# W11 and x11 of the first pair loaded in the places of T2 and S3, the sums of W blocks on VectorE, T2 resident for all pairs

**Trace summary.** How to read it: one execution, slowest core, us unless ns; L and a number is a source line. 1 busy time by engine, 2 the same in 40 slices (tenths; PEclk the granted TensorE clock), 3 DMA queues, 4 the chain that set the end, 5 groups by cost and what they waited for, 6 DMA issues and landing times. The chain is left out here.

```text
span 2232.6 us, 24897 instructions
## 1 busy us (share of the span) xinstructions
PE 2027.0 (91%) x8682; PEld 1623.7 (73%) x8682; DVE 1247.6 (56%) x1632; ACT 686.6 (31%) x1035; POOL 478.1 (21%) x307
## 2 busy tenths in 40 slices
PE   7788979999999999999999999998888888888945
PEld 6566857887777888888888888786776776777733
DVE  3484558644368736458736458634555545555443
ACT  3322323332235333234333234432222213212210
POOL 4564234110021211012201012000222222222224
PEclk9889989999999999999999999999999999998956
DMA  6676558555466745356745356622555554555547
GB/s 219 232 254 234 197 182 264 179 184 171 159 202 200 235 130 189 124 197 219 236 129 185 131 196 219 211 71 76 174 190 183 188 190 168 188 191 171 194 132 268
DMA packets 194050, 416.57 MB, mean 187 GB/s; under 512 B 26564, under 2 KB 27588, under 8 KB 193798
## 3 DMA queue, kind: packets, MB, share of 16 engines
q1 hardware_dynamic: 147846, 322.68, 44.9%
q10 hardware_dynamic: 46080, 92.30, 10.9%
HBM read 322.61 MB, written 92.27 MB: 186 GB/s over the span
## 5 line engine op out<-in xcount | busy, mean ns | idle before, releaser
L1481 PE MATMUL bank<-xop,wsp 128*128 128x512 f32 x1792 | 716.6, 400 | 52.8 <-DVE xop L1063 38.5
L1482 PE MATMUL bank<-xop,wsp 128*128 128x512 f32 x1792 | 706.8, 394 | 0.0
L1483 PE MATMUL bank<-xop,wsp 128*128 128x512 f32 x1792 | 705.2, 394 | 0.0
L1481 PEld LDWEIGHTS bank<-xop,wsp 128*128 128x128 f32 x1792 | 341.3, 190 | 142.0 <-DVE xop L1063 43.6
L1482 PEld LDWEIGHTS bank<-xop,wsp 128*128 128x128 f32 x1792 | 341.5, 191 | 75.0 <-issue 3.8
L1483 PEld LDWEIGHTS bank<-xop,wsp 128*128 128x128 f32 x1792 | 341.1, 190 | 73.7
L1063 DVE TENSOR_TENSOR wsp<-wraw,wsp 128x1024 fp32r<-128x1024 f32 x216 | 288.1, 1334 | 166.0 <-ACT wsp L771 165.7
L771 ACT ACTIVATE wsp<-wraw 128x1024 fp32r<-128x1024 f32 x216 | 227.9, 1055 | 304.8 <-PE bank L1483 266.4
L765 POOL TENSOR_TENSOR r_h<-r_h,r_x 128x512 f32<-128x512 f32 x128 | 167.0, 1305 | 620.5 <-DMA r_h<-h_dram 620.5
L1519 PE MATMUL bank<-h_sp,wu 128*128 128x512 f32 x512 | 215.6, 421 | 13.6 <-DVE h_sp L1063 13.6
L1145 DVE TENSOR_TENSOR sums<-sums,stage 128x1024 f32<-128x1024 f32 x116 | 164.0, 1414 | 93.5 <-ACT stage L857 93.5
(11 more groups left out here) (154 smaller groups left out, 2073.5 us busy)
## 6 DMA issues: line engine op xcount, KB each, us to landing
xraw<-in_x SPq DMA_DIRECT2D x264, 256.0 KB, 4.2
wraw<-in_w SPq DMA_DIRECT2D x131, 512.0 KB, 3.8
wraw<-t_dram SPq DMA_DIRECT2D x104, 512.0 KB, 3.5
h_dram<-stage ACTq DMA_DIRECT2D x128, 256.0 KB, 4.0
hraw<-h_dram SPq DMA_DIRECT2D x128, 256.0 KB, 3.7
r_x<-in_x SPq DMA_DIRECT2D x128, 256.0 KB, 4.1
r_h<-h_dram SPq DMA_DIRECT2D x128, 256.0 KB, 3.4
out<-o_st ACTq DMA_DIRECT2D x128, 256.0 KB, 3.5
```

The lines of the kernel that those rows point to most:

```text
L1481: pe.matmul(ps, wsp[:, slot, 0, f], x_hi(i), start=(k == 0), stop=False)
L1482: pe.matmul(ps, wsp[:, slot, 0, f], x_lo(i), start=False, stop=False)
L1483: last = pe.matmul(ps, wsp[:, slot, 1, f], x_hi(i), start=False, stop=(k == HT - 1))
```

**Timings so far.**

| | us |
|---|---|
| median of three runs | 2245.46 (2236.41 to 2247.35) |
| profiled execution | 2234.41 |
| its span | 2232.6 |
| TensorE (matmul) busy | 2027.0 (91%) |
| VectorE busy | 1247.6 (56%) |
| ScalarE busy | 686.6 (31%) |
| GpSimd busy | 478.1 (21%) |

**Reference program.**

```python
# x: (8, 512, 2048); _L0_cond_ref is called with adapter_ids = itok_B_6_15
def _L0_cond_ref(x, adapter_ids, base_weight, base_bias, lora_A_w, lora_B_w):
    result = jnp.einsum('bsd,od->bso', x, base_weight) + base_bias
    A = lora_A_w[adapter_ids]
    Bw = lora_B_w[adapter_ids]
    h = jnp.einsum('bsd,brd->bsr', x, A)
    lora_out = jnp.einsum('bsr,bor->bso', h, Bw)
    result = result + lora_out
...
def _L0_ffn_ref(hidden_states, ...):   # on the result of _L0_cond_ref
    query = hidden_states @ Wq.T
    rq = query @ Wr.T
    rk = aux_keys @ Wr.T
    router_scores = jnp.einsum('bsr,nr->bsn', rq, rk) / np.sqrt(RDIM) + log_rel
    top_scores, top_idx = jax.lax.top_k(router_scores, K)
    sel_keys = aux_keys[top_idx]
    attn = jnp.einsum('bsd,bskd->bsk', query, sel_keys) / np.sqrt(BOT) + log_rel[top_idx]
    w = jax.nn.softmax(attn, axis=-1)
    aux_out = jnp.einsum('bsk,bskh->bsh', w, aux_values[top_idx])
    aux_out = aux_out @ Wvd.T @ Wvu.T
    u = _uncertainty(hidden_states, Wu1, bu1, Wu2, bu2)
    u_norm = jnp.clip((u - TAU_LOW) / (TAU_HIGH - TAU_LOW), 0.0, 1.0)
    gate = jax.nn.sigmoid(gate_w1 * u_norm + gate_bias)
    gate = jnp.where(gate < EARLY_EXIT, 0.0, gate)
    return hidden_states + gate[..., None] * aux_out
...
x = x + _L0_ffn_ref(_L0_cond_ref(...), ...)
```

**Patch.** In the first pair W11 is loaded into t_res, where T1 and later T2 are made, and the split for M1 reads it there; x11 is loaded into v_t, where S3 is made, and isn't read a second time. The second blocks for T1 and T2 come through wraw, by a timetable (T1_AT, T2_AT). VectorE makes the sums of W blocks instead of GpSimd. T4's loads and sums run at tiles 18 to 25 instead of 16 to 23, T1's second making at 37 to 44 instead of 36 to 43. T2 is no longer stored or loaded: t_res holds it for M6 of all pairs. What used t_res's place from the second pair on (values, keys, factors) moves to the last pair, by the same steps.

```diff
@@ -77,8 +77,8 @@
 
     h_dram = nc.dram_tensor("h_dram", (NB, KT, P, S), f32, kind="Internal").ap()
     s2_dram = nc.dram_tensor("s2_dram", (HT, P, S), f32, kind="Internal").ap()
-    t_dram = nc.dram_tensor("t_dram", (4, HT, P, WT), f32, kind="Internal").ap()
-    T1, T2, T3, T4 = range(4)
+    t_dram = nc.dram_tensor("t_dram", (3, HT, P, WT), f32, kind="Internal").ap()
+    T1, T3, T4 = range(3)
...
-        T1_AT, T2_AT, T4_AT, T3_AT, T1B_AT = -1, HT, 2 * HT, 3 * HT - 3, 5 * HT - 4
-        entries = []
+
+        T1_AT = dict(zip((1, 2, 3, 4, 5, 6, 9, 11), range(HT)))
+        T2_AT = dict(zip((8, 10, 12, 13, 14, 15, 16, 17), range(HT)))
+        T4_AT = {18 + o: o for o in range(HT)}
+        T3_AT = {M7 * HT - 3 + o: o for o in range(HT)}
+        T1B_AT = {M5 * HT - 3 + o: o for o in range(HT)}
+
+
+        entries = [(g, 1, "t1", o) for g, o in T1_AT.items()] + [(g, 1, "t2", o) for g, o in T2_AT.items()] \
+            + [(g, 1, "t4", o) for g, o in T4_AT.items()]
         for g in range(TILES):
             p, q, o = tile_of(g)
-            when = g - 2
-            if p == 0 and q == M6:
-                entries.append((T4_AT + o, 1, "t4", g))
+            if q == M6 or (p == 0 and q == M1):
                 continue
-            if p == 0 and q == M2:
-                entries.append((T2_AT + o, 1, "t2", g))
-            if p == 0 and q == M7:
-                when = T3_AT + o
-            if p == 0 and q == M5:
-                when = T1B_AT + o
-            entries.append((when, 0, "tile", g))
+            early = p == 0 and q in (M7, M5)
+            entries.append((g - 3 if early else g - 2, 0, "tile", g))
         second = [("wu", j) for j in range(6)] + [("wq", 0), ("wu", 6), ("wu", 7), ("wvu", 0), ("wvu", 1)]
         entries += [(TILES - HT + i, 2, kind, j) for i, (kind, j) in enumerate(second)]
         entries.sort(key=lambda e: (e[0], e[1], e[3]))
...
-        x_entries = [("x11", 0, k) for k in range(HT)]
-        for k in range(HT):
-            x_entries += [("a11", 0, k), ("a21", 0, k)] + ([("x12", 0, k)] if k < 4 else [])
-        x_entries += [("x12", 0, k) for k in range(4, HT)]
+            order = [(g, 0, "t1", i) for g, i in T1_AT.items()] + [(g, 1, "t2", i) for g, i in T2_AT.items()] \
+                + [(g, 2, "t4", i) for g, i in T4_AT.items()] + [(g, 3, "t3", i) for g, i in T3_AT.items()] \
+                + [(g, 4, "t1b", i) for g, i in T1B_AT.items()]
+            return [e[2:4] for e in sorted(order)].index((what, o)) + 1
+
+
+        x_entries = [("x12", 0, k) for k in range(4)] + [("a21", 0, k) for k in range(6)] \
+            + [("x12", 0, 4), ("x12", 0, 5), ("a21", 0, 6), ("x12", 0, 6), ("x12", 0, 7), ("a21", 0, 7)]
+        FIRST_X = (("x12", 1), ("a21", 0), ("a21", 1), ("a21", 3), ("x12", 4), ("x12", 4), ("x12", 6), ("a21", 7))
...
-        VALUES_AT = {PAIR + M6 * HT + i: i for i in range(KT)}
+        LAST = (NPAIR - 1) * PAIR
+        VALUES_AT = {LAST + M7 * HT + i: i for i in range(KT)}
...
                     if old == "tile":
                         p, q, o = tile_of(og)
                         sp.wait_ge(wl_ready, og + 1)
-                        if p == 0 and q == M1:
-                            sp.wait_ge(t_ready, t_count("t1", o))
                         if p == 0 and q in (M7, M5):
                             wait_stored(sp, "tile", og)
-                    elif old == "t2":
-                        sp.wait_ge(t_ready, t_count("t2", og % HT))
+                    elif old in ("t1", "t2"):
+                        sp.wait_ge(t_ready, t_count(old, og))
...
                     sp.dma_start(into, w[KT, :, g * WT:(g + 1) * WT]).then_inc(done, 16)
+                elif kind == "t1":
+                    sp.dma_start(into, w[HT + g, :, 0:WT]).then_inc(done, 16)
+                elif kind == "t2":
+                    sp.dma_start(into, w[HT + g, :, WT:2 * WT]).then_inc(done, 16)
+                elif kind == "t4":
+                    sp.dma_start(into, w[g, :, WT:2 * WT]).then_inc(done, 16)
...
-                        which = {M6: T2, M7: T3, M4: T4, M5: T1}[q]
                         if p == 0:
-                            wait_stored(sp, "t4", M6 * HT + o)
-                        elif which == T2:
-                            sp.wait_ge(t2_out, 16 * HT)
+                            wait_stored(sp, "t4", o)
                         else:
                             wait_all_stored(sp)
-                        src = t_dram[which, o]
+                        src = t_dram[{M7: T3, M4: T4, M5: T1}[q], o]
                     sp.dma_start(into, src).then_inc(done, 16)
...
             def load_t(o):
-                sp.dma_start(t_res[:, o, :], w[HT + o, :, 0:WT]).then_inc(tb_in[o], 16)
+                sp.dma_start(t_res[:, o, :], w[o, :, 0:WT]).then_inc(tb_in[o], 16)
+
+            def load_x11(k):
+                sp.dma_start(v_t[:, k, :], x[0, k]).then_inc(v_in[k], 16)
 
             sp.dma_start(ids_sb[:], ids).then_inc(ids_in, 16)
-            load_x(0)
-            load_w(0)
-            load_x(1)
-            load_x(2)
+            load_x11(0)
+            load_t(0)
+            load_x11(1)
+            load_x11(2)
             sp.wait_ge(ids_in, 16)
             load_a(0)
-            for n in range(3, HT):
-                load_x(n)
-            load_w(1)
-            load_t(0)
+            for k in range(3, HT):
+                load_x11(k)
+            load_t(1)
             sp.dma_start(bias_sb[:], base_bias).then_inc(small_in, 16)
             sp.dma_start(bu1_sb[:], bu1).then_inc(small_in, 16)
             sp.dma_start(wu2_sb[:], wu2).then_inc(small_in, 16)
             for dst, src in ((bu2_sb, bu2), (gw_sb, gate_w1), (gb_sb, gate_bias)):
                 sp.dma_start(dst[:], src.broadcast_to([P, 1])).then_inc(small_in, 16)
 
-            nw, nx = 2, HT
+            nw, nx = 0, 0
             for g in range(TILES):
                 p, q, o = tile_of(g)
                 while nw < len(entries) and entries[nw][0] <= g + 1:
                     load_w(nw)
                     nw += 1
-                if g < HT - 1:
-                    load_t(g + 1)
+                if g < HT - 2:
+                    load_t(g + 2)
 
                 if p == 0 and q == M1:
...
-                if g == PAIR + M2 * HT + 4:
+                if g == LAST + M6 * HT + 7:
+                    sp.wait_ge(wl_ready, LAST + M7 * HT)
...
-            def make_t1(o):
-                wait_w(pool, "tile", o)
-                pool.wait_ge(tb_in[o], 16)
-                pool.tensor_tensor(t_res[:, o, :], t_res[:, o, :], w_raw("tile", o), SUB).then_inc(t_ready, 1)
...
             def make_s3(p, k):
-                first = "a11" if p == 0 else "x11"
-                wait_x(pool, first, p, k)
                 wait_x(pool, "a21", p, k)
-                if p > 0:
+                if p == 0:
+                    pool.wait_ge(v_in[k], 16)
+                    pool.wait_ge(xl_ready, x_index(0, M1, k) + 1)
+                    first = v_t[:, k, :]
+                else:
+                    wait_x(pool, "x11", p, k)
                     pool.wait_ge(h_ready, h_index(p - 1, M5, k) + 1)
-                pool.tensor_tensor(v_t[:, k, :], x_raw("a21", p, k), x_raw(first, p, k), SUB).then_inc(s3_ready, 1)
+                    first = x_raw("x11", p, k)
+                pool.tensor_tensor(v_t[:, k, :], x_raw("a21", p, k), first, SUB).then_inc(s3_ready, 1)
 
...
             def split_w_hi(g):
                 p, q, o = tile_of(g)
                 wait(act, main_done, g - NW + 1)
-                if p == 0 and q == M6:
-                    act.wait_ge(t_ready, t_count("t2", o))
+                if q == M6 or (p == 0 and q == M1):
+                    if q == M1:
+                        act.wait_ge(tb_in[o], 16)
+                    else:
+                        act.wait_ge(t_ready, t_count("t2", o))
                     src = t_res[:, o, :]
                 else:
                     wait_w(act, "tile", g)
@@ -791,17 +751,12 @@
                         act.wait_ge(t_ready, t_count("t1b", o))
                     src = w_raw("tile", g)
                 to_hi(wsp[:, g % NW, 0, :], src).then_inc(wh_ready, 1)
-                if p == 0 and q == M6:
-                    act.dma_start(t_dram[T2, o], src).then_inc(t2_out, 16)
-                if p == 0 and q == M7:
-                    act.dma_start(t_dram[T3, o], src).then_inc(t_out[W_PLACE["tile", g] % NWR], 16)
-                if p == 0 and q == M5:
-                    act.dma_start(t_dram[T1, o], src).then_inc(t_out[W_PLACE["tile", g] % NWR], 16)
+                if p == 0 and q in (M7, M5):
+                    act.dma_start(t_dram[T3 if q == M7 else T1, o], src).then_inc(t_out[W_PLACE["tile", g] % NWR], 16)
 
             def store_t4(o):
                 act.wait_ge(t_ready, t_count("t4", o))
-                act.dma_start(t_dram[T4, o], w_raw("t4", M6 * HT + o))\
-                    .then_inc(t_out[W_PLACE["t4", M6 * HT + o] % NWR], 16)
```

(88 more changed lines are left out.)

**Predicted.** It took TensorE as starved in the first 400 us, with bytes setting the pace of M1 and M2. Gains of 12 + 8 + 5 + 20 = 45 us from 2245.5 gave 2200 us, range 2182 to 2224.

**Outcome.** Faster: a run takes 2.8% less time than it did.

The changed kernel takes 2179.76 us (median of four, 2172.68 to 2183.24), the kernel before 2241.77 us in the same comparison (2236.41 to 2247.35): a ratio of 0.9719, 95% interval 0.9681 to 0.9757. The two profiled executions took 2183.24 and 2234.41 us, with spans of 2181.4 and 2232.6 us. The traces thus hold 51.2 us of the 62 us between the medians: the profiled execution of before was 7.4 us faster than its median, that of after 3.5 us slower than its own.

The account below looks back on a forecast made before the run.

Parts of the forecast that it names:

- forecast 20 us in the first 150 us: First pair, M1 and M2: 2 MB less to move and two second W blocks put off; 12 us before 100, 8 after.
- the 5 up to 300: First pair, 150 to 300 us of the trace before: 5 us taken as gain, with no mechanism given.
- the 20 up to 350: First pair, 300 to 350 us: W loads one tile later no longer hold up the queue; 20 of 26 us back.
- the loads would come after the store: First pair, 300 to 350 us: the W loads whose slots wait for T1's store come one tile later, after that store.
- priced VectorE's sums only as load on VectorE: First pair: 40 sums of about 1.26 us add 50 us to VectorE, which is busy 83 us of 150.
- missing matmuls: First 400 us: 1386 matmuls against 1782 at the steady rate; the missing 396 are worth 89 us.
- Later pairs, forecast 0: Later pairs: 12 MB less of T2 read, but TensorE is busy throughout; values pass moves as the same work; nothing counted.
- The fear that VectorE would wait in order for slots: VectorE's waits hold back TensorE's splits; with a values-pass stall in the last pair, 60 us lost, 2260 us; slower 0.03.

**Why the sum was too small, and one of its reasons wrong.**

M1, M2, M6, M7, M4, M5 and M3 are the seven products of a pair in their order, and so the stages of its time. What follows is about the first pair where nothing else is said.

**The main cause.** The first pair of the kernel before had stages that were held back by the order of one load queue, in two places, and each can be repaired alone in the kernel before, with nothing else of the change. Issuing each W21 block ahead of the W11 load that waits for a slot took M1 and M2 from 125.1 to 102.1 us (the kernel from 2239 to 2217.4 us). Shifting T1's second making by one tile took M5 from 74.8 to 54.4 us (the kernel from 2241 to 2228.0 us). The change has 104.2 and 53.7 us in the same places: 42 of the 50 us that its first pair gains. It reaches M1 and M2 in another way: W11 lies in t_res and holds no slot until T1 is made. With the sums of W blocks put back on GpSimd in the changed kernel, these stages stayed short (M1 and M2 104.8, M5 53.2 us), so the faster engine has no part in them.

**M1 and M2, forecast 20 us in the first 150 us, measured 20.9 in the two stages: a wrong reason, and the size right by luck.** I had taken 12 us before 100 us and 8 behind it, because the stage moved data at 219 to 249 GB/s, read as its limit, and the change reads 2 MB less. That rate was no limit: the kernel before, with the same bytes and only two loads in another order, moved 288 GB/s through M1 and M2 instead of 232, and with the 2 MB read again the changed kernel's M1 and M2 took 100.9 us instead of 104.2. It was a chain of latency that ran through a slot, 8.5 us a round where a tile takes 6.2: the queue waited for T1 to free a slot, and only behind that load came the W21 block that the next T1 needed. The failed step is to read a transfer rate as a bound without asking what each load had waited for; the wait that ended the queue's idle time, GpSimd's T1, was in the trace.

**Where the sum came out too small.** The terms were given for stretches of the trace before, and M6 begins there at 133 us. Compared at equal counts of matmuls, the changed kernel is 22.5 us ahead where the kernel before stood at 100 us, 25.8 at 150, 30.5 at 300 and 51.7 at 350 us. So the 20 us up to 150 us became 25.8, the 5 up to 300 became 4.7, and the 20 up to 350 became 21.2; all that follows gives back 0.5. The term that was mis-sized is the one for the first 150 us, the same that was reasoned from bytes: 21 us of its 25.8 are gained by the end of M2, and 4.8 in the first 18 us of M6, for which the forecast had no mechanism. The 5 us from 150 to 300 had no reason either, and came out by luck.

**M5, forecast 20 us, measured 21.1: the mechanism held.** The load queue stood behind a slot of W whose store ScalarE had not yet issued (the queue idle from 309 us, the store issued at 317.9, the load at 320.8), and the x blocks behind it came late. Moving only that place, in either kernel, moved M5: 74.8 to 54.4 us in the kernel before, 53.7 to 66.2 us in the changed one. One detail was off: I wrote that the loads would come after the store. The queue still waits 29.5 us for those stores in the changed kernel's M5, against 43.9 us, but TensorE no longer waits for x operands there.

**M6 and M7, 116.5 us before and 107.0 after: the sums on VectorE.** With them back on GpSimd, at the same tiles, M6 and M7 took 128.2 us. So the faster sums are worth 21.2 us here, and what else the change does to these stages costs 11.7. I had priced VectorE's sums only as load on VectorE. Two things shrink with the faster engine: the time that a slot is held for its sum (2.6 to 1.22 us), and the slowing of VectorE's own splits (1.94 to 1.22 us). That they shorten the round of load, sum and store through three slots is my reading; no run tells the two apart, none has T4's sums at their old tiles, and none has VectorE's sums in the kernel before. "GPSIMD Engine Reference" of the Trainium skill says in its introduction that VectorE is roughly twice as fast at elementwise arithmetic; here 2.1 to 2.2 times, so it agrees. "SBUF — State Buffer" of the Trainium skill, section "SBUF: two separate sides", says that VectorE with two SBUF inputs and a GpSimd instruction that reads SBUF lock each other out of a shared port pair for a whole instruction. What the trace shows is of that kind: with the sums on GpSimd, VectorE's instructions of 128x1024 took 1.21 to 1.23 us where no GpSimd instruction overlapped them and 1.95 us in the mean where one did, though no run here looked at the port itself. Taking away T2's stores, the other candidate, is worth little: with them put back the two stages took 108.1 us.

**What no term had: the clock.** Where TensorE waited, the granted clock fell as well: 0.84 in M5 before (a mix of 1.2 and 2.4 GHz) and 0.97 after, 0.93 and then 1.00 in M1 and M2. About 16 of the 51.5 us gained in M1, M2, M6, M7 and M5 are matmuls that ran faster (estimated from TensorE's busy time, 261.5 against 245.7 us for the same matmuls). The forecast counted missing matmuls, and that held both parts without naming the second.

**Later pairs, forecast 0.** The values and router work moved from the second pair to the last gave 20.5 us and took 18.3. The 12 MB of T2 not read again brought nothing that shows: the third pair is 333.3 us long in both.

**The fear that VectorE would wait in order for slots** came true only in small: in M6 and M7 VectorE stood 18.5 us before its sums waiting for loads, and TensorE's waits for low parts of x and W there were 8.5 us.

**The whole.** By stages the change is worth 50.2 + 20.5 - 18.3 us, less 1.3 us behind the products: 51.2 us with the start's 0.1, against 45 forecast. The prediction then took 45 from the median, 2245.5, and gave 2200 us with a floor of 2182; measured are 2179.8, 2 us below the floor. So about 6 us of the 20 are the term for the first 150 us. The other 14 lie in the medians: that of the kernel before was 2241.8 us when measured beside the changed kernel, 4 less than the 2245.5 that I subtracted from, and the two medians lie 62 us apart, 11 more than the profiled executions. Where those 11 us lie no trace shows, and their cause stays open. But the part behind the products, whose work is the same in all eight profiled runs, took from 791.9 to 800.5 us, while the third pair took 333.3 us in each. In the three longest, 798 us and more, the granted clock there was 0.874 to 0.879, in the others 0.882 to 0.888. The range was too narrow for that.

**What to carry to other kernels.**

Before a rate in GB/s is taken for the limit of a stage, look at the load queue's own waits: if the start times of its loads repeat with a period longer than the compute of a tile, follow one round, and see whether a load that has its space free stands behind one that waits. Moving that load ahead, or a wait for a store one tile later, gave here as much as a rebuild of the stage. When work moves to another engine, price it in the round of the buffer that it holds, not only in the busy time of the engine.

**What was not expected of the hardware.**

A second read of 2 MB in stages that already moved 250 GB/s cost nothing: M1 and M2 took 100.9 us with it and 104.2 us without. With two loads in another order, the kernel before moved 288 GB/s in stages that had stood at 232. Up to 338 GB/s were moved in one stretch of 20 us of the changed kernel, between 200 and 220 us:

```profile
200.00:220.00 20.00, 20.00 (x90) 16.46 (x89) 14.56 (x19) 8.83 (x12) 0.00 (x0) 1.00 0.98 338
```

The steady stages repeat to 0.1 us over pairs and kernels (M2 49.0 us, M4 49.0 us), and stages that are held back to about 2 us, so a stage's length in one trace is a finer measure than the time of the whole, whose executions spread over 8 to 13 us.
